# Three gates over an image: another order of work within each step of phase 2

### Which function is being tuned?

```python
def _gate(z, w, b):
    z = jnp.stack([z.max(axis=1), z.mean(axis=1)], axis=1)
    return sigmoid(conv7x7(z, w) + b)

mean, var = x.mean(axis=(0, 2, 3)), x.var(axis=(0, 2, 3))
x_norm = (x - mean) * rsqrt(var + EPS) * bn_w + bn_b
x1 = transpose(x_norm, (0, 2, 1, 3))
o1 = transpose(_gate(x1, wH, bH) * x1, (0, 2, 1, 3))
x2 = transpose(x_norm, (0, 3, 2, 1))
o2 = transpose(_gate(x2, wW, bW) * x2, (0, 3, 2, 1))
o3 = _gate(x_norm, wS, bS) * x_norm
out = x + gamma * (o1 + o2 + o3) / 3.0
```

### What was edited?

In each step of phase 2 ScalarE scales first and normalises after it; VectorE multiplies first and takes the maximum after it; TensorE sums the gates of the next unit first, then the channels, and the taps of the channel maxima come last of the three. The units that GpSimd multiplies become 2, 6, 16, 20 and 24 of each image in place of 1, 5, 15, 19 and 23. The operations and their sizes stay.

```diff
--- before.py
+++ after.py
@@ -89,7 +89,7 @@
     H_CONV = {15 + n: range(2 * TAPS * n // 5, 2 * TAPS * (n + 1) // 5) for n in range(5)}
     H_SIGMOID = max(H_CONV) + 1
     FILL = UNITS - LEAD
-    ON_POOL = (1, 5, 15, 19, 23)
+    ON_POOL = (2, 6, 16, 20, 24)
     assert max(STACK_NEW) < UNITS and min(POOLS) > min(S_MAX) and min(EARLY) > max(SIGMOID) - UNITS
 
 
@@ -732,8 +732,6 @@
                 for s in range(FILL if fill else 0, UNITS):
                     m, k, f = pooled_unit(j, s)
                     pooling = not (last and s + LEAD >= UNITS)
-                    if pooling:
-                        normalise(m, k, f, fill or (first and s + LEAD < UNITS), fill)
                     if goes(TURNED, s, fill, last):
                         csum_leaves(gate_image(j, TURNED[s]), TURNED[s], fill)
                     if goes(SIGMOID, s, fill, last):
@@ -744,6 +742,8 @@
                         scale(j, s // HALVES, s % HALVES, first, last)
                         if on_pool(s, last):
                             gates_to_sbuf(j, s, first)
+                    if pooling:
+                        normalise(m, k, f, fill or (first and s + LEAD < UNITS), fill)
                     if goes(TURNED, s, fill, last):
                         take_pools(gate_image(j, TURNED[s]), TURNED[s], fill)
                     if goes(STACK_OLD, s, fill, last):
@@ -895,6 +895,8 @@
 
             def steps(j, fill=False, first=False, last=False):
                 for s in range(FILL if fill else 0, UNITS):
+                    if not fill and not on_pool(s, last):
+                        gate_unit(j, s // HALVES, s % HALVES, last)
                     u = s + LEAD - (s + LEAD + 1) % 2
                     pooling = u >= (UNITS if fill else 0) and not (last and u >= UNITS)
                     m, k = j + u // UNITS, u % UNITS // HALVES
@@ -902,8 +904,6 @@
                         wmax_tile(m, k, fill)
                     if pooling and u < s + LEAD:
                         cmax_tile(m, k, fill)
-                    if not fill and not on_pool(s, last):
-                        gate_unit(j, s // HALVES, s % HALVES, last)
                     if goes(C_TURNED, s, fill, last):
                         take_s_max(gate_image(j, C_TURNED[s]), C_TURNED[s], fill)
                     if last and s in DVE_ADDS:
@@ -1153,11 +1153,6 @@
                 for s in range(FILL if fill else 0, UNITS):
                     m, k, f = pooled_unit(j, s)
                     pooling = not (last and s + LEAD >= UNITS)
-                    s_first = goes(S_MAX, s, fill, last)
-                    if s_first:
-                        conv_s_max(gate_image(j, S_MAX[s]), S_MAX[s])
-                    if pooling and not s_first:
-                        csum_unit(m, k, f, fill)
 
                     if s + 1 < UNITS and not fill:
                         spread(j, (s + 1) // 2, (s + 1) % 2, first, last)
@@ -1165,8 +1160,10 @@
                         if fill:
                             pe.wait_ge(consts, CONSTS)
                         spread(j + 1, 0, 0, fill)
-                    if pooling and s_first:
+                    if pooling:
                         csum_unit(m, k, f, fill)
+                    if goes(S_MAX, s, fill, last):
+                        conv_s_max(gate_image(j, S_MAX[s]), S_MAX[s])
                     if s in EARLY and not (last and EARLY[s][0] == UP):
                         part, taps = EARLY[s]
                         conv_w_mean(gate_image(j, part), part, taps)
```

### What did one profiled run look like?

The page is one execution under the profiler, slowest core; times in us unless marked ns, Lnnn a source line. Parts: engine busy times, 40 slices in busy tenths (PEclk is TensorE's granted clock), DMA queues, the critical chain, the costliest instruction groups (busy, mean ns, idle before and its releaser), DMA issues.

```text
span 2546.1 us, 56959 instructions
## 1 busy us (share of the span) xinstructions
PE 1982.2 (78%) x20344; PEld 1398.9 (55%) x20344; DVE 2421.5 (95%) x1730; ACT 1995.3 (78%) x2042; POOL 2242.0 (88%) x1304
## 2 busy tenths in 40 slices
PE   6998998998996777777777777777777777677774
PEld 6988898888884444444444444443443444334341
DVE  7999999999998999999999999999999999999996
ACT  5787787786885788888888788888878888788875
POOL 8999999999996689888898889888888898888978
PEclk9999999999997777776777677777776777767775
DMA  9999999899850599999999999999999999999985
GB/s 327 411 410 410 392 374 385 338 375 377 347 210 14 202 320 317 318 325 313 325 324 313 308 328 321 315 320 315 320 317 314 327 323 309 311 315 314 322 309 226
DMA packets 254637, 810.74 MB, mean 318 GB/s; under 512 B 48378, under 2 KB 59940, under 8 KB 254500
## 3 DMA queue, kind: packets, MB, share of 16 engines
q1 hardware_dynamic: 251096, 802.33, 89.2%
q10 hardware_dynamic: 3404, 6.30, 0.6%
HBM read 532.19 MB, written 276.34 MB: 318 GB/s over the span
## 4 chain that ended last, share of the span: by engine, by line
POOL 44%; DMA 23%; issue 18%; DVE 7%; SPq 4%; PE 2%; ACT 1%; POOLq 1%; ACTq 0%; DVEq 0%
POOL image L550 20%; DMA out<-image 17%; POOL scaled L498 12%; DMA image<-in_x 4%; POOL cmax_b L501 4%; DVE gates_ps L792 3%; POOL gates_sb L544 3%; SPq L311 1%; SPq L383 1%; DVE wmax L867 1%; DVE cmax_b L877 1%; PE conv_ps L1030 1%; DMA via_lines<-a_row_w 1%; POOL z_h L518 1%; DVE scaled L894 1%
## 5 line engine op out<-in xcount | busy, mean ns | idle before, releaser
L550 POOL TENSOR_TENSOR image<-image,scaled 128x1024 f32<-128x1024 f32 x419 | 988.4, 2366 | 185.8 <-DVE scaled L894 185.1
L644 ACT ACTIVATE normed<-image,small 128x1024 f32<-128x1024 f32 x512 | 632.1, 1236 | 200.7 <-DMA image<-in_x 151.9
L700 ACT ACTIVATE scaled<-image,small 128x1024 f32<-128x1024 f32 x496 | 612.4, 1235 | 83.1 <-POOL image L550 81.0
L867 DVE TENSOR_REDUCE wmax<-normed 128x16 f32<-128x2048 f32 x256 | 581.4, 2271 | 32.1 <-ACT normed L644 31.1
L1021 PE MATMUL csum_ps<-normed,mean_strip 128*32 128x128 f32 x8192 | 428.9, 345 | 220.4 <-ACT normed L644 201.2
L877 DVE TRANSPOSE_TENSOR_REDUCE cmax_b<-normed 128x64 f32<-128x2048 f32 x256 | 588.9, 2300 | 0.0
L792 DVE SCALAR_TENSOR_TENSOR gates_ps<-image,small,gates_ps 128x1024 f32<-128x1024 f32 x480 | 585.9, 1281 | 0.0
L597 ACT ACTIVATE pix<-image,small 128x2048 f32<-128x2048 f32 x256 | 513.6, 2006 | 45.6 <-issue 14.8
L894 DVE TENSOR_TENSOR scaled<-gates_ps,scaled 128x1024 f32<-128x1024 f32 x421 | 505.6, 1201 | 31.9 <-ACT scaled L700 28.0
L1021 PEld LDWEIGHTS csum_ps<-normed,mean_strip 128*32 128x32 f32 x8192 | 249.9, 133 | 458.9 <-ACT normed L644 366.2
L928 PE MATMUL conv_ps<-ident,image 128*128 128x128 f32 x4096 | 467.2, 274 | 9.6 <-DMA image<-in_x 9.6
(11 more groups left out here) (116 smaller groups left out, 1710.0 us busy)
## 6 DMA issues: line engine op xcount, KB each, us to landing
image<-in_x SPq DMA_DIRECT2D x256, 1024.0 KB, 9.9
out<-image SPq DMA_DIRECT2D x512, 512.0 KB, 5.3
image<-in_x SPq DMA_DIRECT2D x480, 512.0 KB, 5.0
kept_pools<-normed ACTq DMA_DIRECT2D x16, 384.0 KB, 4.4
z_h<-kept_pools SPq DMA_DIRECT2D x32, 128.0 KB, 3.6
pix<-via_s SPq DMA_DIRECT2D x240, 12.0 KB
bands<-via_lines SPq DMA_DIRECT2D x1, 2688.0 KB, 13.3
z_w<-kept_pools SPq DMA_DIRECT2D x16, 128.0 KB, 4.4
```

The costliest lines, as they stand in the source:

```text
L550: pool.tensor_tensor(image[:, r, f, :], image[:, r, f, :], product, ALU.add).then_inc(added, 1)
L644: act.activation(normed[:, k % 2, f, :], image[:, k, f, :], ACT.Identity, scale=col(A, f), bias=col(D, f)).then_inc(normed_ready, 1)
L700: act.activation(scaled_unit(s, last), image[:, r, f, :], ACT.Identity, scale=col(A3, f), bias=col(D3, f)).then_inc(scaled_ready, 1)
L867: dve.tensor_reduce(wmax[:, :, k * ROWS:(k + 1) * ROWS], normed[:, k % 2].rearrange("p f (r w) -> p f r w", w=W), AX.X, ALU.max).then_inc( ...
```

### What were the times without the change?

| | before |
|---|---|
| median of 3 runs | 2538.56 us (2530.41 to 2540.28) |
| the profiled execution | 2547.82 us, span 2546.1 us |
| VectorE (DVE) busy | 2421.5 us, 95% |
| GpSimd (POOL) busy | 2242.0 us, 88% |
| ScalarE (ACT) busy | 1995.3 us, 78% |
| TensorE (PE) busy | 1982.2 us, 78% |
| moved | 810.74 MB, 318 GB/s on average |

### Faster or slower?

Run time went up by 3.2%.

The changed kernel takes 2618.3 us (median of 4 runs, 2614.47 to 2623.15) against 2539.42 us for the kernel before (4 runs): a ratio of 1.032, 95% interval 1.029 to 1.035, so 79 us slower. In the two profiled executions the span grew from 2546.1 to 2612.7 us.

The account below looks back on a forecast made before the run. VectorE's maxima bound phase 2, with 58.4 us idle the most regainable; less 15 for sums and 15 to 20 for new waits leaves 20 to 30. With transfers close, 16 us counted: 2523 us, between 2495 and 2550.

Parts of the forecast that it names:

- VectorE sets the pace in phase 2: From about 0.9 ms on, VectorE's maxima set the pace; its 58.4 us of idle time is the most to be regained.
- A late reload: ScalarE's reload waits (151.1 us) delay scaling and product; the new order gives about 1.20 us extra room before the row maximum.
- Half of the waits for scaled units would stay: VectorE's 26.5 us of waits for scaled tiles: half stay, hanging on GpSimd's sums; after 15 to 20 us new waits, 20 to 30 gained.
- The gain of 16 us: Whole kernel: 16 us counted in all, since the close transfers keep all 58 us from coming; 2523 us predicted.
- The transfers: DMA share of 0.96 to 0.97 in two steady windows of phase 2, so not all 58 us can come.
- GpSimd's even products: GpSimd's products in phase 2 change places with the maxima like the rest; worth nothing by themselves.
- The way to the other side: Channel sum behind gate sum, channel means at 32 places, 1 us each; 48 us lost, 20 back, near 2566 us; slower: 0.17.
- the late taps: Later taps on TensorE delay the gates by another 0.5 us at each of 32 places.

### Why was the prediction wrong?

It gave 2523 us, 16 us less than before, and at most 2550; measured were 2618.3 us, 79 us more than before. The main cause of the loss is one call on ScalarE. Taking the channel means out of PSUM had a normalising of 1.24 us ahead of it in its step. The change moved the normalising down, and left the call ahead of the scaling. So ScalarE meets TensorE's channel sum of the unit it has just normalised, and waits 0.84 to 2.65 us (34.5 us in 29 waits) before the scaling that the next product needs. With that call alone moved behind the normalising, and all else of the change kept, the kernel took 2542.03 us against 2542.28 us for the kernel before (ratio 0.9991, interval 0.9972 to 1.0011).

The waits themselves are 34.5 us and the loss is 79. VectorE's idle time ahead of its products shows where the rest comes from. Added up over 14 images, the move took 31.8 us off the two products right behind the means (steps 7 and 25: 45.9 to 14.1) and 42.5 us off steps 26 to 29 (51.6 to 9.1), while 12.4 us net came up at other steps. So the late start runs on: the taps, the sigmoids (their wait for the taps 87.1 us, with the call moved 37.6) and GpSimd's splitting of the gates (72.2 us, with the call moved 35.5) stand behind it.

Point by point:

- **VectorE sets the pace in phase 2, and no work is added.** Held: its busy time is 2423.4 us against 2421.5, and what it lost is idle time. In 1,600 us that is 114.8 us, all of it ahead of products, against 58.4 us, 29.1 of it ahead of products.
- **A late reload would no longer hold up VectorE.** Held, more fully than forecast: its idle time ahead of the row maxima went from 29.3 to 0.0 us.
- **Half of the waits for scaled units would stay and 15 to 20 us of new ones would come, so 20 to 30 us are gained.** This is the step that failed. The new waits were taken as a small lump without going through ScalarE's list. In place of 15 to 20 us more, the idle time ahead of products came up by 85.7 us in 1,600 us. VectorE's waits for scaled units, of which 15 us were to stay, went from 26.5 to 96.6 us.
- **The gain of 16 us itself.** It did not come even without that cost: with the means moved the ratio is 0.9991, and with the taps first as well 0.9975, which is 6 us. With the means moved alone, VectorE waits 0.5 us for normalised tiles, but 46.3 for scaled ones (26.5 before). ScalarE waits 8.6 us for reloads (151.1 before) but 219.8 us for GpSimd's sums (70.6 before): scaling now is the first thing in a step, and its slot comes free only when GpSimd has added the unit two steps back. VectorE's idle time is 52.0 us in the stretch, against 58.4. By these waits the slack found another bound. The transfers are no looser either: their share over these 1,600 us is 0.95, where it was 0.94.
- **GpSimd's even products are worth nothing by themselves.** Wrong. In the changed kernel odd units took 2628.61 us and even ones 2618.3; with the taps first, odd units took 2620.9 us and even ones 2574.11. The product of an odd step covers the normalising that the row maximum behind it needs.
- **The way to the other side, named beforehand.** The two places in each of 16 images, the means and the late taps were named, at 1 us and 0.5 us each, which led to 2566 us. The places were right and the price was too low: 79 us over 32 places is 2.5 us each, where 1.5 was said, and no 20 us came back against it. And the late taps cost little by themselves: in the order of before, taps last took 2547.84 us against 2542.3 (ratio 1.0019); with the means late, the kernel took 2542.03 us with the taps late and 2536.23 with them first. Only together with the early means did they cost 44 us.

The clock is part of the picture and was not separated. In the changed kernel the 28 row taps of the upper half took 3.26 us, as at the lower level of 1.2 GHz, in 12 of 14 images between 950 and 2500 us; with the means moved they took 1.75 us in 10 of 14. Over 900 to 2500 us the granted clock was 0.71 in the changed kernel, 0.73 before and 0.74 with the means moved. A lower clock isn't needed for a loss: with ScalarE's order put back and all else changed the granted clock of this stretch was 0.74, and the kernel still took 2606.6 us. How much of the 79 us it carries stays open.

The Trainium skill, "PSUM — Partial Sum Buffer", section "Engine vs sequencer instructions", says that the queues of ScalarE, VectorE and GpSimd are strict FIFO. By that rule a wait holds up work behind it that is ready. The trace agrees: in the changed kernel a scaling whose slot had been free since 1589.30 starts at 1590.85, 0.18 us after the taking of the means and behind their 1.28 us wait, and with the means moved it starts 1.18 us after the normalising ahead of it began, with no wait. The Trainium skill, "Perfetto Trace Analysis", section "Optimization Strategy", says that the same gap repeating on the engine that should be saturated can mean too few buffers. The gap here did repeat, at the same steps of every image, and came from the order of one engine's list: with all buffers as they were, moving a call took the idle time at step 25 from 25.7 to 6.6 us in 14 images.

### What carries over to other kernels?

When a piece of work is moved in one engine's list, look at what now stands right behind its new and its old neighbours: an instruction that takes another engine's result needs some work between it and what that result is made from. Go through the rare steps one by one; here what changed at steps 6 and 24 of 32 set the time. And don't add up the gains of single repairs: putting the taps first gave 44 us, taking the means later another 38 on top, and the second alone gave 76.

### What did the runs show of the hardware?

Four kernels with different orders of work (the changed one; the same with odd units for GpSimd; with TensorE's order put back; with the taps first and odd units) settled at the same 112.6 us an image, to 0.1 us, for the last nine images or more, while the kernel before varied from 105.3 to 113.0 us. Their places of idle time differed. In each of them, at one of the two halves or at both, the 28 row taps took 3.26 us in image after image, so the fall of TensorE's clock kept step with the work. What fixes the 112.6 us was not found.
